# First batch's two-byte hash rows: eight table gathers replaced by TensorE products of ones and zeros

## The chip, the cores and the metric

One core of one Trainium2 chip runs the whole program. The metric is the device time of one execution in microseconds (us), as a median over several executions. Five engines run side by side: TensorE (PE, with its weight loads PEld), VectorE (DVE), ScalarE (ACT), GpSimd (POOL) and SyncE (SP, which here only issues transfers). They wait for one another through semaphores that the kernel writes by hand.

## The reference, cut to what matters

The model reads bytes `x` of shape (2, 1024) with values 0 to 63. Its first stage embeds each position by four hashes over the last 2, 4, 8 and 16 bytes; each hash picks one of 1,024 rows of 64 numbers in a table of its own. A softmax over the four rows, scored against a query, mixes them.

```python
for w in WINDOWS:                              # 2, 4, 8, 16
    acc = jnp.zeros_like(c); p = 1
    for j in range(w):
        acc = acc + _shift_right(c, j) * p
        p = p * BASE % HASH_MOD                # 257, 1024
    hs.append(acc % HASH_MOD)
...
scale_embeds = jnp.stack([hash_tables[s][hidx[:, :, s]] for s in range(len(WINDOWS))], axis=2)
q = byte_emb @ Wq + bq
scores = jnp.einsum('bte,btse->bts', q, scale_embeds) / jnp.sqrt(jnp.float32(E))
w = jax.nn.softmax(scores, axis=-1)
hash_feat = jnp.einsum('bts,btse->bte', w, scale_embeds)
```

A depthwise convolution, a gated linear recurrence with a small MLP, relative attention and a mixture of eight experts follow. They are not touched by the change.

## The kernel before

**Units.** The 2 x 1024 positions are worked in four units of 512: units 0 and 1 are the halves of batch 0, units 2 and 3 those of batch 1. A unit has four tiles of 128 positions.

**Hashes and gathers.** TensorE multiplies banded matrices with the transposed bytes (lines 1015 and 1016), VectorE masks the sums to row numbers `idx`, hash by hash (lines 650 and 651), and GpSimd then issues 64 indirect transfers (line 421): for each unit, each of the four hashes and each tile, one gather of 128 rows of 256 bytes into `emb` (shown as `prob`, whose memory it borrows). Semaphore `gathered0` to `gathered3` count 16 gathers per unit.

**TensorE's and VectorE's preparation.** SP issues the loads in a written order: bytes, `ident`, `band`, the bytes copied to 68 partitions (`ld_oh`, with the small `iota`), eight shifted rows (`ld_sh`), `emb3`, then the weights in two packs with their columns and rows (`ld_w`). VectorE makes one-hot rows of the bytes (line 657) and match features (line 659), then small tables (lines 666 to 702). TensorE multiplies two small tables (lines 1019 and 1021, the second of which waits for `ld_w`).

**The order of steps.** Every engine runs the same written list, `PROLOGUE`, and takes the steps that it has a part in. For each unit `windows` step 0 computes the scores (TensorE's query products, line 1035, for units 0 and 1 together ahead of unit 0; VectorE lines 715 to 719; ScalarE's Exp), `windows` step 1 the mix `hf` (lines 722 to 729), `hidden` the transposes of `hf` (line 1005), copies to `hfT`, the convolution (line 1052), its Silu `cf`, the product to `h` (line 1057) and its Silu `hT`. The list begins:

```python
PROLOGUE = (
    *(step for c in range(NC) for step in (
        ("windows", 0, c, 0), ("windows", 0, c, 1), ("hidden", 0, c, 0), ("hidden", 0, c, 1), ("hidden", 0, c, 2))),
    ("tail", 0, 0), ("tail", 0, 1), ("windows", 1, 0, 0), ("tail", 0, 2), ("windows", 1, 0, 1), ("tail", 0, 3),
```

So on every engine unit 0's last `hidden` step stands ahead of unit 1's first `windows` step. After both units `tail` of batch 0 starts. All of ScalarE's work is issued from line 440. Exp and Silu need different tables there; a change of table is an ACT_TABLE_LOAD.

Of the kernel before, what the change touches and what calls it, by code (L numbers as in the profile page):

```python
# [9 lines left out]
I32 = mybir.dt.int32  # L10
U16 = mybir.dt.uint16
U32 = mybir.dt.uint32
ALU = mybir.AluOpType
ACT = mybir.ActivationFunctionType
# [15 lines left out]
OFFSETS = (1, 2, 4, 8)  # L30
BASE, MOD = 257, 1024
KC = 4
SCH = 32
# [105 lines left out]
def constants():  # L139
# [5 lines left out]
    for k, w in enumerate(WINDOWS):  # L145
# [20 lines left out]
        "pair": pair.astype(np.float32).reshape(NE, NPAIR * P),  # L166
        "iota": np.arange(P, dtype=np.float32)[:, None],
        "keyrow": (keyrow.view(np.uint32) >> 16).astype(np.uint16),
# [26 lines left out]
def tower(nc, a):  # L195

    with ExitStack() as ctx:
# [16 lines left out]
        emb3 = sb("emb3", [E, V + H + E])  # L214
        iota = sb("iota", [P, 1])
        xi, xf = sb("xi", [B * NT, P], I32), sb("xf", [B * NT, P])
# [80 lines left out]
        spare = bias[:, 1].rearrange("p n h w -> p (n h w)").bitcast(I32)  # L297
        xrep, xsh = spare[0:V + NW, 0:B * T], spare[0:V + NW, B * T:2 * B * T]

        def c128(name):  # L300
# [30 lines left out]
        def _(sp):  # L331
# [6 lines left out]
            flat = a["x"].rearrange("b t -> (b t)").rearrange("(o n) -> o n", o=1)  # L338
            load("ld_oh", xrep, flat.to_broadcast([V + NW, B * T]))
            load("ld_oh", iota[:], a["iota"])  # L340
            sp.wait_ge(sem("xsh_set"), 1)
# [15 lines left out]
            for b in range(B):  # L357
# [15 lines left out]
                for c in range(NC):  # L373

                    i = b * NC + c
                    ns = slice(c * TC, (c + 1) * TC)
                    sp.wait_ge(sem("padded"), i + 1)
                    sp.wait_ge(sem("pad_zero"), b + 1)
                    sp.wait_ge(sem("padmid"), TC * (i + 1))
                    sp.dma_start(skew[b, ns].rearrange("n h p c -> p (n h) c"),  # L380
                                 bias[:, b, ns].rearrange("p n h c -> p (n h) c")).then_inc(sem(f"skew_out{c}"), 16)
                    if c == 0:
                        stack((1, 2))
                    sp.wait_ge(sem(f"skew_out{c}"), 16 * (b + 1))
                    for g in range(2):
                        half = bias[HALF * g:HALF * g + HALF, b, ns].rearrange("p n h w -> p (n h) w")
                        sp.dma_start(half[:, :, HALF * g:HALF * g + 2 * HALF], skewed(skew, b, ns, g)
                                     ).then_inc(sem(f"biased{i}"), 16)
# [11 lines left out]
        def _(pool):  # L400
# [15 lines left out]
            for i in range(B * NC):  # L416
                for k in range(NW):
                    if not i:
                        pool.wait_ge(sem("idx"), k + 1)
                    for n in range(i * TC, (i + 1) * TC):  # L420
                        pool.indirect_dma_start(emb[:, n, k, :], None, a["table"],  # L421
                                                bass.IndirectOffsetOnAxis(ap=idx[:, k, n:n + 1].bitcast(U32), axis=0)
                                                ).then_inc(sem(f"gathered{i}"), 16)
            n_corners = 0
            for b in range(B):
# [12 lines left out]
        def _(act):  # L438
# [5 lines left out]
            def windows(b, c, k):  # L444

                if k == 0:
                    i = b * NC + c
                    act.wait_ge(sem("sc_shift"), i + 1)
                    af(sc[:].rearrange("p n k -> p (n k)"), sc[:].rearrange("p n k -> p (n k)"), ACT.Exp, "sc_exp",
                       scale=E ** -0.5)  # L450
# [170 lines left out]
        def _(dve):  # L621
# [9 lines left out]
            def rsqrt(x, n):  # L631
# [4 lines left out]
                for _ in range(3):  # L636
# [10 lines left out]
                          ).then_inc(sem("xcol"), 1)  # L647
            for k in range(NW):
                dve.wait_ge(sem("pe_hash"), k + 1)
                link(v.tensor_copy(hi32[:, k, :], bank[4 + k][:, 0:B * NT]))  # L650
                v.tensor_scalar(idx[:, k, :], hi32[:, k, :], MOD - 1, k * MOD, ALU.bitwise_and, ALU.bitwise_or
                                ).then_inc(sem("idx"), 1)
            link(v.memset(states, 0.0))
            v.memset(bias[:, 0, :, :, 0:LPAD], 0.0).then_inc(sem("pad_zero"), 1)

            dve.wait_ge(sem("ld_oh"), 32)
            v.tensor_scalar(onehot[0:V, :], xrep[0:V, :], iota[0:V, :], None, ALU.is_equal).then_inc(sem("onehot"), 1)
            dve.wait_ge(sem("ld_sh"), 16 * 8)
            v.tensor_tensor(onehot[V:V + NW, :], xrep[V:V + NW, :], xsh[V:V + NW, :], ALU.is_equal
                            ).then_inc(sem("onehot"), 1)  # L660
            dve.wait_ge(sem("onehot"), 2)
            v.memset(bias[:, 1, :, :, 0:LPAD], 0.0).then_inc(sem("pad_zero"), 1)

# [41 lines left out]
            def windows(b, c, k):  # L705
# [4 lines left out]
                if k == 0:  # L710
                    dve.wait_ge(sem("pe_q"), i + 1)
                    if i:
                        dve.wait_ge(sem("hf"), i)
                    dve.wait_ge(sem(f"gathered{i}"), 16 * NW * TC)
                    link(v.tensor_tensor(prod[:], es, bank[i % 2 * 2][:, 0:TC * E].rearrange("p (n o e) -> p n o e", n=TC, o=1)
# [285 lines left out]
        def _(pe):  # L1001
# [10 lines left out]
            pe.wait_ge(sem("xcol"), 1)  # L1012
            for k in range(NW):
                o = bank[4 + k][:, 0:B * NT].rearrange("p (b n) -> p b n", b=B)
# [5 lines left out]
            pe.wait_ge(sem("ld_w"), 16 * 4)  # L1020
            mm(bank[2][0:E, 256:256 + NR], c64("wpos"), c64("encT"), start=True, stop=True).then_inc(sem("pe_tab"), 1)
            pe.wait_ge(sem("tab"), 20)
            pe.wait_ge(sem("onehot"), 2)
# [410 lines left out]
```

## Time and profile before

| | us |
|---|---|
| median of 3 runs | 402.44 (401.92 to 403.2) |
| the profiled execution, its own time | 404.34 |
| its span, first to last instruction | 402.5 |
| PE busy | 289.6 |
| DVE busy | 237.2 |
| ACT busy | 166.5 |
| POOL busy | 77.5 |

The profile shows one execution of its own. Starts count from the beginning of the span. A product of float32 matrices shows as two MATMUL records, so "x16" is eight products.

### The profile page before, as it was taken

The page shows a single profiled execution, that of the slowest core. Times are in us where ns is not written, and L with a number is a line of the kernel's source. Part 1 is how long each engine was busy: PE and PEld are TensorE (multiplying, and loading weights), DVE is VectorE, ACT ScalarE, POOL GpSimd, SP SyncE. Part 2 cuts the span into 40 slices and gives each one's busy share as a digit, 9 for nine tenths or more (in the row PEclk, how much of TensorE's full clock was granted, in tenths as well). Part 3 has the DMA queues.
Part 4 walks back from the last instruction along what each step waited for, and adds up shares of the span by engine and source line. Part 5 has one row for each costly group of instructions (what it writes and reads, how often), then busy time and mean ns, then how long its engine had stood idle before and what let it go on. Part 6 is the DMA issues. An engine that isn't in the chain of part 4 may idle for free.

```text
span 402.5 us, 4708 instructions
## 1 busy us (share of the span) xinstructions
PE 289.6 (72%) x1642; PEld 133.5 (33%) x1645; DVE 237.2 (59%) x681; ACT 166.5 (41%) x274; POOL 77.5 (19%) x86
## 2 busy tenths in 40 slices
PE   3014717644695787458669999999998798997984
PEld 3013201432243574236113343443344334432321
DVE  1487060796378693539995577668677511348453
ACT  0001403201744225324106466655764676574362
POOL 7777777770000001010101000000000000000000
PEclk9999955655989578959755799999999999999699
DMA  5711111110000079965998000000000000000011
GB/s 142 154 31 24 26 26 26 28 26 7 0 0 3 0 156 222 247 133 132 239 226 187 0 2 1 2 2 0 2 0 2 2 1 2 0 2 1 0 28 26
DMA packets 25095, 21.19 MB, mean 53 GB/s; under 512 B 4312, under 2 KB 21036, under 8 KB 25004
## 3 DMA queue, kind: packets, MB, share of 16 engines
q1 hardware_dynamic: 23024, 18.80, 21.3%
q0 software_dynamic: 2048, 2.10, 2.8%
q8 instruction: 13, 0.21, 0.2%
q14 instruction: 10, 0.08, 0.1%
HBM read 12.50 MB, written 8.39 MB: 52 GB/s over the span
## 4 chain that ended last, share of the span: by engine, by line
PE 46%; DVE 28%; POOL 8%; issue 8%; ACT 7%; DMA 2%; SPq 0%; DVEq 0%; ACTq 0%
PE ps L1202 8%; POOL prob L421 8%; PE ps L1236 7%; PE ps L1178 6%; PE ps L1005 3%; DVE mx L880 3%; PE ps L1217 2%; PE ps L1336 2%; PE ps L1208 2%; PE ps L1324 2%; PE ps L1139 2%; PE ps L1114 2%; DVE mx L878 2%; PE ps L1052 1%; DVE xn L789 1%
## 5 line engine op out<-in xcount | busy, mean ns | idle before, releaser
L440 ACT ACTIVATE prob<-ps 128x512 f32<-128x512 f32 x128 | 72.5, 595 | 44.6 <-PE ps L1202 39.3
L421 POOL DMA_INDIRECT prob<-in_table,idx x64 | 63.4, 991 | 20.6 <-issue 19.2
L878 DVE TENSOR_REDUCE mx<-ps 128x1 f32<-128x96 f32 (+6 forms) x56 | 36.7, 655 | 30.1 <-PE ps L1178 30.0
L1202 PE MATMUL ps<-qst,kst 102*128 102x512 bf16 (+9 forms) x232 | 50.4, 298 | 1.2 <-ACT prob L440 0.7
L1178 PE MATMUL ps<-kst,qst 96*128 96x512 bf16 x128 | 44.7, 438 | 8.6 <-DVE mx L884 8.6
L880 DVE TENSOR_REDUCE mx<-ps 128x1 f32<-128x864 f32 (+6 forms) x56 | 36.3, 649 | 6.8 <-PE ps L1178 6.8
L1236 PE MATMUL ps<-prob,vt 128*32 128x512 f32 x256 | 34.9, 618 | 0.0
L432 POOL COPY bias<-pend 64x1024 f32<-64x1024 f32 x4 | 4.1, 1029 | 116.3 <-DMA skewed<-bias 89.7
L440 ACT ACT_TABLE_LOAD x9 | 11.5, 1283 | 35.8 <-DVE sc L719 35.7
L1217 PE MATMUL ps<-ident,bias 128*128 128x128 f32 x64 | 19.5, 304 | 6.1 <-ACT prob L440 3.7
L1202 PEld LDWEIGHTS ps<-qst,kst 102*128 102x128 bf16 (+2 forms) x232 | 17.5, 99 | 18.1 <-ACT prob L440 10.2
L1178 PEld LDWEIGHTS ps<-kst,qst 96*128 96x128 bf16 x128 | 10.3, 102 | 37.1 <-DVE mx L884 23.4
L884 DVE CUSTOM_DVE_ANT_0 junk<-ps,bias 128x192 bf16<-128x192 f32 (+1 forms) x64 | 21.8, 340 | 0.0
L798 DVE TENSOR_TENSOR hT<-hT,act_s 128x512 f32<-128x512 f32 x12 | 8.5, 739 | 18.7 <-ACT act_s L440 18.7
L440 ACT ACTIVATE bias<-ps,fbi,fsc 128x512 f32<-128x512 f32 x22 | 16.0, 769 | 8.3 <-PE ps L1336 5.8
L440 ACT ACTIVATE qst<-ps 12x512 bf16<-12x512 f32 x16 | 9.4, 587 | 18.8 <-PE ps L1251 18.4
L1217 PEld LDWEIGHTS ps<-ident,bias 128*128 128x128 f32 x64 | 9.3, 145 | 18.8 <-ACT prob L440 10.7
L1114 PE MATMUL ps<-hT,w 128*128 128x512 f32 x24 | 13.3, 684 | 2.7 <-DVE hT L798 2.7
L1212 PE MATMUL ps<-ident,bias 128*32 128x32 f32 x112 | 14.3, 211 | 0.0
L1005 PE MATMUL ps<-ident,hf 128*64 128x128 f32 x16 | 3.8, 385 | 14.6 <-DVE hf L729 14.5
L440 ACT ACTIVATE hT<-ps,cols 128x512 f32<-128x512 f32 x8 | 5.9, 732 | 19.9 <-PE ps L1005 15.5
L1208 PE MATMUL ps<-ident,bias 128*32 128x32 f32 x112 | 14.1, 208 | 0.0
(217 smaller groups left out, 466.9 us busy)
## 6 DMA issues: line engine op xcount, KB each, us to landing
skewed<-bias SPq DMA_DIRECT2D x4, 1536.0 KB, 11.3
bias<-skewed SPq DMA_DIRECT2D x8, 512.0 KB, 7.5
query_key_parts<-part SPq DMA_DIRECT2D x6, 256.0 KB, 2.1
qst<-query_key_parts SPq DMA_DIRECT2D x12, 128.0 KB, 5.9
kst<-query_key_parts SPq DMA_DIRECT2D x12, 128.0 KB, 6.2
prob<-in_table,idx POOLq DMA_INDIRECT x64, 2.4
w<-in_w SPq DMA_DIRECT2D x1, 576.0 KB, 13.7
bias<-in_x SPq DMA_DIRECT2D x1, 544.0 KB
```

Source lines behind the costliest of these rows:

```text
L421: pool.indirect_dma_start(emb[:, n, k, :], None, a["table"], bass.IndirectOffsetOnAxis(ap=idx[:, k, n:n + 1].bitcast(U32), axis=0)).then_i ...
L440: nc.scalar.activation(out, in_, func, **kw).then_inc(sem(done), 1)
L878: v.tensor_reduce(mx[:, b, n, h, 0:1], s1024[:, 0:lo], AX.X, ALU.max)
L880: v.tensor_reduce(mx[:, b, n, h, 2:3], s1024[:, hi:T], AX.X, ALU.max)
L884: v.tensor_tensor_reduce(out=junk[:, i % 2, 0:hi - lo], in0=s1024[:, lo:hi], in1=bias[:, b, n, h, o:o + hi - lo], scale=1.0, scalar=-3.0e3 ...
L1005: return nc.tensor.transpose(out, in_, ident[0:n, 0:n])
L1114: mm(bank[tower_bank(b) + 1 - l % 2 + 2 * c], c128("mlp")[:, l * H:(l + 1) * H], hT[:, i * CT:(i + 1) * CT], start=True, stop=True).then_i ...
L1178: last = mm(bank[max_bank(u) + 2 * (i % 2) + a_], qst[0:NP6, b, h, n * P:(n + 1) * P], kst[0:NP6, b, h, a_ * 512:(a_ + 1) * 512], start=Tr ...
L1202: return mm(o[:, q0 - t0:q1 - t0], kst[0:rows_, b, h, k * P:(k + 1) * P], qst[0:rows_, b, h, q0:q1], start=start, stop=True, skip_group_ch ...
L1208: done = mm(o[0:EDGE, q:q + EDGE], bias[:, b, k - 1, h, EDGE + P:WIN], ident[:, P - EDGE:P], start=False, stop=True, skip_group_check=True)
L1217: mm(o[:, k * P - t0:(k + 1) * P - t0], bias[:, b, k, h, EDGE:EDGE + P], ident[:], is_transpose=True, start=True, stop=True, skip_group_ch ...
L1236: last = mm(bank[7][32 * h:32 * h + 32, :], vt[:, b, KEYS[u % NC][k], h, :], prob[:, ((u * NT + k) * NH + h) % RING, :], start=(k == 0), s ...
```

## The change

Since 257 is 256 + 1, the two-byte hash is (x[t] + x[t-1]) + 256 (x[t-1] mod 4), modulo 1024, and the first part is at most 126. Each row that it can name lies in the first 128 rows of one of four groups of 256. For batch 0 the change makes four arrays of ones and zeros, 128 x 1024 each (`hot2`), by comparing the hash with the row numbers of each group, and multiplies them with those 4 x 128 table rows (`tab2`): 32 float32 products. ScalarE copies the result out of PSUM into `emb`. The eight gathers of this hash in units 0 and 1 are dropped; batch 1 still gathers all four hashes. The hashes are worked in the order 1, 2, 3, 0. The clearing of the left pad of batch 0's `bias`, whose memory `hot2` borrows, moves from VectorE to GpSimd, behind its gathers.

```diff
@@ constants
-        "iota": np.arange(P, dtype=np.float32)[:, None],
+        "iota": np.arange(P, dtype=np.float32)[:, None] + np.float32(FOLD) * np.arange(4, dtype=np.float32),
@@ sync
-            load("ld_oh", xrep, flat.to_broadcast([V + NW, B * T]))
-            load("ld_oh", iota[:], a["iota"])
+            load("ld_all", xall, flat[:, 0:T].to_broadcast([P, T]))
+            load("ld_all", iota[:], a["iota"])
+            load("ld_tab2", tab2[:], a["table"][0:MOD, :].rearrange("(m s) e -> s m e", m=4)[0:P])
+            load("ld_oh", xrep[:, T:], flat[:, T:].to_broadcast([V + NW, T]))
@@ gpsimd
-                for k in range(NW):
+                for j, k in enumerate(HASHES[0:NW - 1] if i < NC else HASHES):
...
+            pool.wait_ge(sem("pe_hot2"), NC)
+            nc.gpsimd.memset(bias[:, 0, :, :, 0:LPAD], 0.0).then_inc(sem("pad_zero0"), 1)
@@ scalar, windows step 0
+                    if i == 0:
+                        for half in range(NC):
+                            act.wait_ge(sem("pe_hot2"), half + 1)
+                            af(emb[:, half * TC:(half + 1) * TC, 0, :],
+                               bank[4 + half][:, 0:TC * E].rearrange("p (n e) -> p n e", e=E), ACT.Copy, "emb2")
@@ vector
-            v.memset(bias[:, 0, :, :, 0:LPAD], 0.0).then_inc(sem("pad_zero"), 1)
-
-            dve.wait_ge(sem("ld_oh"), 32)
+            dve.wait_ge(sem("ld_all"), 32)
+            v.tensor_copy(idx2[:, 0:1], xall[:, 0:1])
+            link(v.scalar_tensor_tensor(idx2[:, 1:], xall[:, 0:T - 1], float(BASE), xall[:, 1:], ALU.mult, ALU.add))
+            link(v.tensor_scalar(idx2, idx2, MOD - 1, None, ALU.bitwise_and))
+            for m in range(4):
+                v.tensor_scalar(hot2[:, m, :], idx2, iota[:, m:m + 1], None, ALU.is_equal).then_inc(sem("hot2"), 1)
+
+            dve.wait_ge(sem("ld_oh"), 16)
@@ vector, windows step 0
-                    dve.wait_ge(sem(f"gathered{i}"), 16 * NW * TC)
+                    dve.wait_ge(sem(f"gathered{i}"), 16 * (NW if b else NW - 1) * TC)
+                    if not b:
+                        dve.wait_ge(sem("emb2"), c + 1)
@@ tensor, behind the small table products
             mm(bank[2][0:E, 256:256 + NR], c64("wpos"), c64("encT"), start=True, stop=True).then_inc(sem("pe_tab"), 1)
+            pe.wait_ge(sem("idx"), NW)
+            pe.wait_ge(sem("ld_tab2"), 16)
+            pe.wait_ge(sem("hot2"), 4)
+            for c in range(NC):
+                for n in range(TC):
+                    for m in range(4):
+                        last = mm(bank[4 + c][:, n * E:(n + 1) * E], hot2[:, m, (c * TC + n) * P:(c * TC + n + 1) * P],
+                                  tab2[:, m, :], start=(m == 0), stop=(m == 3))
+                last.then_inc(sem("pe_hot2"), 1)
+
             pe.wait_ge(sem("tab"), 20)
```

TensorE's list, from the two small table products to unit 0's convolution (`xcol,band` are the hash products, `qtab` the query products), before:

```order
9 L1016 MATMUL ps<-xcol,band 128x16
10 L1019 MATMUL ps<-emb 64x192
11 L1021 MATMUL ps<-w 64x61
12 L1035 MATMUL ps<-qtab,prob 128x64 x8
13 L1044 MATMUL ps<-prob,gtab 128x512
14 L1005 MATMUL ps<-ident,hf 64x128 x4
15 L1052 MATMUL ps<-hfT,cdiag 64x512 x2
```

and of the change:

```order
9 L1040 MATMUL ps<-xcol,band 128x16
10 L1043 MATMUL ps<-emb 64x192
11 L1045 MATMUL ps<-w 64x61
12 L1052 MATMUL ps<-tab,bias 128x64 x32
13 L1069 MATMUL ps<-qtab,prob 128x64 x8
14 L1078 MATMUL ps<-prob,gtab 128x512
15 L1029 MATMUL ps<-ident,hf 64x128 x4
```

The 32 new products (new line 1052) stand between the product that waits for the weights and the query products of units 0 and 1.

ScalarE's list from its beginning to the Exp of unit 1 (`sc` are the scores), before:

```order
1 L440 ACT_TABLE_LOAD
2 L440 ACTIVATE sc<-sc 128x16
3 L440 ACTIVATE hfT<-ps 64x512 x2
4 L440 ACT_TABLE_LOAD
5 L440 ACTIVATE cf<-ps,cols 64x512
6 L440 ACTIVATE hT<-ps,cols 128x512
7 L440 ACT_TABLE_LOAD
8 L440 ACTIVATE sc<-sc 128x16
```

and of the change:

```order
1 L452 ACT_TABLE_LOAD
2 L452 ACTIVATE prob<-ps 128x4x64 x2
3 L452 ACTIVATE sc<-sc 128x16
4 L452 ACTIVATE hfT<-ps 64x512 x2
5 L452 ACT_TABLE_LOAD
6 L452 ACTIVATE cf<-ps,cols 64x512
7 L452 ACTIVATE hT<-ps,cols 128x512
8 L452 ACT_TABLE_LOAD
9 L452 ACTIVATE sc<-sc 128x16
```

Two copies came in ahead of unit 0's Exp and behind the first table load. Unit 1's Exp stands behind unit 0's `hT` and a table load, as before.

## Rows read from the trace of the kernel before

**Rows 1.** The page: shares of the span, chain by engine.

```profile
span 402.5 us, 4708 instructions
PE 289.6 (72%) x1642; PEld 133.5 (33%) x1645; DVE 237.2 (59%) x681; ACT 166.5 (41%) x274; POOL 77.5 (19%) x86
...
PE 46%; DVE 28%; POOL 8%; issue 8%; ACT 7%; DMA 2%; SPq 0%; DVEq 0%; ACTq 0%
```

**Rows 2.** Chain that ended last, in order of time: start, us, what.

```profile
1.66 4.60 DMA band<-in_band
8.66 1.11 POOL prob L421
...
40.19 0.94 POOL prob L421
...
50.18 2.42 DMA prob<-in_table,idx
52.73 1.23 DVE prod L715
```

**Rows 3.** Timeline of unit 0: start, us, instruction, [idle before <- releaser].

```profile
32.71 1.22 DVE L715 TENSOR_TENSOR prod<-prob,ps 128x1024 f32<-128x1024 f32 x1 [0.21 <-DVE fbi L702]
...
35.68 1.28 ACT L440 ACT_TABLE_LOAD   x1 [35.68 <-DVE sc L719]
36.98 0.21 ACT L440 ACTIVATE sc<-sc 128x16 f32<-128x16 f32 x1
37.22 0.17 DVE L722 TENSOR_REDUCE sm<-sc 128x4 f32<-128x16 f32 x1 [1.62 <-ACT sc L440]
...
39.11 1.89 DVE L729 TENSOR_REDUCE hf<-prod 128x256 f32<-128x1024 f32 x1
...
41.05 1.06 PE L1005 MATMUL ps<-ident,hf 128*64 128x128 f32 x4 [6.03 <-DVE hf L729]
...
47.61 1.12 PE L1057 MATMUL ps<-cf,w 64*128 64x512 f32 x2 [0.77 <-ACT cf L440]
...
48.77 0.69 ACT L440 ACTIVATE hT<-ps,cols 128x512 f32<-128x512 f32 x1 [1.21 <-PE ps L1057]
...
49.48 1.28 ACT L440 ACT_TABLE_LOAD   x1
```

**Rows 4.** Timeline of unit 1, and the start of unit 2.

```profile
52.73 1.22 DVE L715 TENSOR_TENSOR prod<-prob,ps 128x1024 f32<-128x1024 f32 x1 [11.73 <-DMA prob<-in_table,idx]
...
55.65 0.22 ACT L440 ACTIVATE sc<-sc 128x16 f32<-128x16 f32 x1 [4.89 <-DVE sc L719]
55.90 0.17 DVE L722 TENSOR_REDUCE sm<-sc 128x4 f32<-128x16 f32 x1 [0.28 <-ACT sc L440]
...
57.78 1.89 DVE L729 TENSOR_REDUCE hf<-prod 128x256 f32<-128x1024 f32 x1
...
62.08 3.67 PE L1052 MATMUL ps<-hfT,cdiag 128*64 128x512 f32 x4 [1.29 <-ACT hfT L440]
...
66.52 2.07 PE L1057 MATMUL ps<-cf,w 64*128 64x512 f32 x2 [0.77 <-ACT cf L440]
...
80.69 1.22 DVE L715 TENSOR_TENSOR prod<-prob,ps 128x1024 f32<-128x1024 f32 x1 [0.24 <-DVE carry L756]
```

**Rows 5.** Timeline of TensorE, preparation to unit 1's query products.

```profile
21.77 0.47 PE L1021 MATMUL ps<-w 64*64 64x61 f32 x2 [2.38 <-DMA w<-in_w]
29.34 3.67 PE L1035 MATMUL ps<-qtab,prob 64*128 64x64 f32 x16 [7.10 <-DVE vbi L693]
32.95 2.07 PE L1044 MATMUL ps<-prob,gtab 68*128 68x512 f32 x2
...
43.40 3.44 PE L1052 MATMUL ps<-hfT,cdiag 128*64 128x512 f32 x4 [1.29 <-ACT hfT L440]
...
48.58 1.00 PE L1035 MATMUL ps<-qtab,prob 64*128 64x64 f32 x8
```

**Rows 6.** DMA issues: out<-in, KB each, median us from issue to landing.

```profile
bias<-skewed SPq DMA_DIRECT2D x8, 512.0 KB, 7.5
...
bias<-in_x SPq DMA_DIRECT2D x1, 544.0 KB
...
band<-in_band SPq DMA_DIRECT2D x1, 512.0 KB, 4.6
...
xi<-in_x SPq DMA_DIRECT2D x1, 8.0 KB, 1.7
```

**Rows 7.** Timeline of VectorE before the small tables.

```profile
11.89 1.79 DVE L654 MEMSET bias<- 128x2080 f32 x1 [0.50 <-DVE band L653]
...
18.10 1.44 DVE L657 TENSOR_SCALAR prob<-bias,iota 64x2048 f32<-64x2048 int32 x1 [4.41 <-DMA iota<-in_iota]
```

**Rows 8.** Busy time by stretch: PE, PEld, DVE, ACT, POOL, granted clock, DMA share, GB/s.

```profile
0.00:20.00 20.00, 4.78 (x19) 3.95 (x19) 6.36 (x14) 0.00 (x0) 15.07 (x23) 1.00 0.63 149
29.30:33.00 3.70, 3.66 (x17) 3.54 (x17) 2.97 (x17) 0.00 (x0) 2.83 (x3) 1.00 0.14 27
62.00:69.40 7.40, 5.78 (x10) 1.28 (x11) 0.00 (x0) 2.67 (x4) 5.57 (x7) 0.50 0.14 24
```

More of the change, by code:

```diff
@@ L31 @@
 BASE, MOD = 257, 1024
+HASHES = (1, 2, 3, 0)
+FOLD = MOD // 4
 KC = 4
@@ L214, in tower @@
         emb3 = sb("emb3", [E, V + H + E])
-        iota = sb("iota", [P, 1])
+        iota = sb("iota", [P, 4])
+        tab2 = sb("tab2", [P, 4, E])
         xi, xf = sb("xi", [B * NT, P], I32), sb("xf", [B * NT, P])
@@ L298, in tower @@
         xrep, xsh = spare[0:V + NW, 0:B * T], spare[0:V + NW, B * T:2 * B * T]
+        xall = spare[:, 0:T]
+        early = bias[:, 0].rearrange("p n h w -> p (n h w)")
+        hot2, idx2 = early[:, 0:4 * T].rearrange("p (m t) -> p m t", m=4), early[:, 4 * T:5 * T].bitcast(I32)
         def c128(name):
@@ L377, in _ @@
                     sp.wait_ge(sem("padded"), i + 1)
-                    sp.wait_ge(sem("pad_zero"), b + 1)
+                    sp.wait_ge(sem(f"pad_zero{b}"), 1)
                     sp.wait_ge(sem("padmid"), TC * (i + 1))
@@ L416, in _ @@
             for i in range(B * NC):
-                for k in range(NW):
+                for j, k in enumerate(HASHES[0:NW - 1] if i < NC else HASHES):
                     if not i:
-                        pool.wait_ge(sem("idx"), k + 1)
+                        pool.wait_ge(sem("idx"), j + 1)
+                    elif i == NC and not j:
+                        pool.wait_ge(sem("idx"), NW)
                     for n in range(i * TC, (i + 1) * TC):
@@ L647, in _ @@
                           ).then_inc(sem("xcol"), 1)
-            for k in range(NW):
-                dve.wait_ge(sem("pe_hash"), k + 1)
+            for j, k in enumerate(HASHES):
+                dve.wait_ge(sem("pe_hash"), j + 1)
                 link(v.tensor_copy(hi32[:, k, :], bank[4 + k][:, 0:B * NT]))
@@ L653, in _ @@
             link(v.memset(states, 0.0))
-            v.memset(bias[:, 0, :, :, 0:LPAD], 0.0).then_inc(sem("pad_zero"), 1)
-            dve.wait_ge(sem("ld_oh"), 32)
-            v.tensor_scalar(onehot[0:V, :], xrep[0:V, :], iota[0:V, :], None, ALU.is_equal).then_inc(sem("onehot"), 1)
+            dve.wait_ge(sem("ld_all"), 32)
[5 more added lines that the diff above has]
+            dve.wait_ge(sem("ld_oh"), 16)
+            v.tensor_scalar(onehot[0:V, :], xrep[0:V, :], iota[0:V, 0:1], None, ALU.is_equal).then_inc(sem("onehot"), 1)
             dve.wait_ge(sem("ld_sh"), 16 * 8)
@@ L661, in _ @@
             dve.wait_ge(sem("onehot"), 2)
-            v.memset(bias[:, 1, :, :, 0:LPAD], 0.0).then_inc(sem("pad_zero"), 1)
+            v.memset(bias[:, 1, :, :, 0:LPAD], 0.0).then_inc(sem("pad_zero1"), 1)
             dve.wait_ge(sem("ld_w"), 16 * 4)
@@ L1012, in _ @@
             pe.wait_ge(sem("xcol"), 1)
-            for k in range(NW):
+            for k in HASHES:
                 o = bank[4 + k][:, 0:B * NT].rearrange("p (b n) -> p b n", b=B)
```

## Prediction

> **What bounds the kernel now.** I read the page first [rows 1]: TensorE is the busiest engine, and GpSimd is only 19% busy, yet holds 8% of the chain that ended last. The chain in order of time says where [rows 2]: from 8.66 us it goes through GpSimd's gathers, one after another, until the 32nd lands at 50.18 + 2.42 = 52.60 and lets VectorE begin unit 1 at 52.73. Eight gathers fewer can therefore be worth something in this one place. From 40.19, where the 24th is issued, to 50.18, the 32nd, lie eight gathers and 9.99 us, 1.25 each.
>
> Then I read the timeline of both units. Unit 0 does not wait for gathers: VectorE starts it at 32.71, right behind its own preparation (idle 0.21) [rows 3]. Unit 1 waited 11.73 us on VectorE for the table rows [rows 4]. ScalarE's Exp for unit 1 ran at 55.65, after a wait for the scores that began when it had finished unit 0's `hT` (48.77 + 0.69) and the table load behind it (49.48 + 1.28 = 50.76). So a second bound lies 4.89 us behind the first: in ScalarE's list unit 1's Exp comes behind unit 0's `hT`. Whatever delays unit 0 pushes this one.
>
> **The change, part by part.**
>
> *Gathers.* With 24 instead of 32, unit 1's rows land at about 40.19 + 2.42 = 42.6, 10.0 earlier; unit 0's need 12 instead of 16 and never bound.
>
> *VectorE's additions.* A copy, a float op over 1,023 int32, a mask and four comparisons of 1,024 elements. Line 657 took 1.44 us for 2,048 elements of this kind [rows 7], so five of 1,024 take 0.72 each if halved, 3.6; the two-operand op is nearest to line 715's 1,024 elements, 1.22 [rows 3]; with gaps, some 5.2 us. It loses the 1.79 us clearing. Starting at 11.4 (11.89 less the 0.50 of idle time before the clearing) it ends near 17, and line 657 waited until 18.10 for its load anyway. Cover: the 4.41 us wait. If that cover is gone, VectorE still has 38.7 - 32.7 = 6 us in hand by the sum below. I count it at nothing. The clearing on GpSimd comes after its last gather and is wanted only before batch 0's attention bias leaves, tens of us later; without that cover it would cost about its 1.79.
>
> *When TensorE may start the products.* They stand behind line 1021, which waited for the weights until 21.77 [rows 5]; the ones and zeros are ready at 17, so the weights release them. The loads ahead of the weights change. New: 512 KB to 128 partitions, like `band`, 4.6 us to landing, of which a small transfer's fixed part must come off; and 128 KB in 512 pieces of 256 bytes, nearest to the bias loads with 1,024 pieces of 512 bytes, 7.5 us [rows 6]. I subtract 1.7, what the 8 KB of bytes took [rows 6], as the fixed part from both (band 2.9, pieces 5.8, half of it 2.9). Gone: half of the 68-partition load. It landed late, 18.10 [rows 7], against `band`'s landing at 1.66 + 4.60 = 6.26 [rows 2], so it took up to 11.8 and half of it is 5.9. Sum: +2.9 + 2.9 - 5.9 = -0.1. Bounds: if the table slice costs only its bytes (128 KB at band's pace, 0.7), -2.3. If all transfers share one pipe, the net 369.5 KB more (512 + 128 + 1.5 - 272) at the 149 GB/s of the first 20 us [rows 8] are +2.5. I take -0.1, the value from the closest shapes.
>
> The Trainium skill, "DMA: Bandwidth & Descriptors", on how many engines a DMA is split over, says that a transfer uses the largest number up to 16 that divides its outer dimension: 68 partitions give 4 engines, 128 give 16. By it the slowest four carry 17 x 4 KB + 8 x 4 KB + 8 KB = 108 KB where they carried 136 KB, and an estimate from 11.8 us for 136 KB is 2.4 us earlier; the rows agree in that 544 KB were so much slower than `band`'s 512. It would shift the sum by -2.3.
>
> *The products.* 32 products are 64 records. The same width (128 weights, 64 columns, float32) took 3.67 us for 16 records at 29.34, 0.229 each, and 1.00 for 8 at 48.58, 0.125 each [rows 5]. The first is the lower level, 1.2 GHz, although the page's clock reads 1.00 there [rows 8]: the product behind it, line 1044, took 1.03 a record, as line 1057's same 512 columns did (2.07 for two) in the stretch granted 0.50 [rows 4, 8]. So 3.7 us of just these products, back to back, did not raise the clock; four records of 512 columns over 3.44 us at 43.40 did, since line 1057 then took 1.12. I take the lower level throughout: 64 x 0.229 = 14.7 us. Bounds: 64 x 0.125 = 8.0 and 14.7.
>
> *Unit 0.* Products start at 21.77 + 0.47 - 0.1 = 22.1 and end at 36.8. Query products of unit 0, 8 records, 1.8: 38.65. VectorE starts unit 0 at 38.7 instead of 32.71: **+6.0 us**. ScalarE's second copy (near 0.4, at 36.9) lies beside them. Its first table load now precedes the copies, so the Exp follows the scores at once: -1.28. The Exp ran 35.68 - 32.71 = 2.97 after the start; then 41.67, scores back at 41.9, `hf` at 41.9 + 3.78 = 45.7 [rows 3].
>
> *Unit 1.* VectorE begins its scores at 45.75, 7.0 earlier than 52.73: gathers (42.6) are in. They are ready at 48.7. But ScalarE first has to finish unit 0: from `hf` (41.00) to the end of `hT` (49.46) it took 8.46, with line 1057 at the higher level, 1.12. With line 1052 starting elsewhere I take line 1057 at the lower, as in unit 1, 2.07: 9.41. So `hT` ends at 55.1, the table load at 56.4, Exp at 56.65, and `hf` of unit 1 comes 59.67 - 55.90 = 3.77 later [rows 4]: 60.4 instead of 59.67. The wait for gathers is gone, and ScalarE's wait for unit 0 stands in its place.
>
> **Sum:** +0.7 us. Behind `hf` of unit 1 the order and durations stay; unit 2 began behind VectorE's own work, not behind gathers (80.69, idle 0.24 [rows 4]), and unit 3 comes later still. The profiled execution took 404.34 (span 402.5 and 1.84 around it), which becomes 405.0; it lies 1.9 above the median, and the median of 402.44 becomes **403.1**. With line 1057 at the higher level the sum is -0.2, 402.2. About 0.3% (1.2 us) is what measurements of this kernel can tell from no change.
>
> **Rivals.**
>
> *TensorE speeds up during the products.* If half the records ran at 0.125: 32 x 0.229 + 32 x 0.125 = 11.3, query products 1.0; unit 0 starts at 34.5, 4.2 earlier than forecast, sum -3.5, 398.9. For it: 14 us of dense work is four times what the row shows. Against it: those 3.7 us changed nothing. Chance 0.12. The Trainium skill, "TensorE: Matmul & The Clock Gate", Part 1, says that sustained activity releases the throttle; by it this rival is what happens, and the row at 29.34 does not agree with that for these narrow products.
>
> *Loads arrive earlier.* The halved 68-partition load weighs more than the new ones: weights 1 to 2.3 us earlier, sum down to -1.5, 400.9. For it: that load was by far the slowest for its size. Against it: 512 pieces of 256 bytes are many. Chance 0.13. Line 657 would start before 18.10.
>
> *Loads arrive later; this ends on the slow side.* The weights land behind 369.5 KB more. At +2.5 unit 0 starts at 41.3, sum +3.3, 405.7; it decides once line 1021 starts later than 22.2 (0.5 more than now gives +1.2). For it: all loads share the engines. Against it: the slowest load is halved. Chance 0.13.
>
> *The forecast,* products at the low level, weights within 1 us of now: 0.62, own range 401.4 to 404.3.
>
> **How the numbers follow.** Faster by over 0.3% (below 401.2): the first rival and about half of the second: 0.20. Slower (above 403.65): the third rival and a quarter of the forecast, which sits 0.5 below that line: 0.29. Within: 0.51. The range 400.6 to 404.9 leaves out the first rival and the far end of the third, together under 0.2.
>
> **What would show it.** The table-slice products: 64 records, near 0.229 each, starting near 22.1. Line 715 of unit 0 near 38.7, idle before it ended by the query products. No wait of VectorE on gathers for unit 1; its scores near 45.8 and the Exp of unit 1 near 56.5, directly behind a table load, with VectorE waiting some 7 us for it. `hf` of unit 1 at 60.4. Wrong would be: records near 0.125 (unit 0 early, a gain of some us), weights at another time than 21.7, or unit 1's Exp ahead of that table load.

## The result and the profile after

The changed kernel takes 399.33 us (median of 20 runs, 393.18 to 402.3) against 401.94 us for the kernel before (20 runs in turn with it, 397.98 to 403.82). The ratio is 0.9882 with a 95% interval of 0.9846 to 0.9918: 1.2% faster, 4.7 us. Ratios here are taken from executions within 1.5% of each kernel's fastest, where only 9 of the changed kernel's 20 lie and all 20 of the kernel before. Over all 20 the means are 398.4 and 401.3, a difference of 2.8 us (0.7%), and the medians differ by 2.6. That the changed kernel is faster holds either way; by how much stays open between 0.7% and 1.2%. I had forecast 403.1 and no change that can be measured.

The page of the kernel after:

```profile
span 396.3 us, 4842 instructions
PE 302.8 (76%) x1706; PEld 146.1 (37%) x1709; DVE 239.7 (60%) x687; ACT 167.5 (42%) x276; POOL 73.5 (19%) x79
```

TensorE is busy 13 us longer and the program is shorter: shares say nothing here. The chain that ended last (start, us, what) now begins with the large weight pack, not with gathers [rows 2]:

```profile
9.03 9.10 DMA w<-in_w
18.64 13.84 PE ps L1052 x64
32.48 1.91 PE ps L1069 x8
34.41 1.23 DVE prod L739
```

The timeline gives the waits, which answer to [rows 3 to 5]. TensorE's preparation and unit 0:

```profile
18.17 0.47 PE L1045 MATMUL ps<-w 64*64 64x61 f32 x2 [3.72 <-DMA w<-in_w]
18.57 13.91 PE L1052 MATMUL ps<-tab,bias 128*128 128x64 f32 x64
...
34.41 1.22 DVE L739 TENSOR_TENSOR prod<-prob,ps 128x1024 f32<-128x1024 f32 x1 [4.87 <-PE ps L1069]
...
37.34 0.22 ACT L452 ACTIVATE sc<-sc 128x16 f32<-128x16 f32 x1 [4.43 <-DVE sc L743]
...
39.47 1.88 DVE L753 TENSOR_REDUCE hf<-prod 128x256 f32<-128x1024 f32 x1
```

Unit 0 starts at 34.41, 1.7 us later than before, behind its query products; the new products are 64 records of 0.217 us. Then unit 1 (still one timeline, new line 739 is old line 715, 1091 is 1057):

```profile
43.23 1.22 DVE L739 TENSOR_TENSOR prod<-prob,ps 128x1024 f32<-128x1024 f32 x1 [1.88 <-DMA prob<-in_table,idx]
...
45.94 0.17 DVE L743 TENSOR_TENSOR sc<-sc,sm 128x16 f32<-128x16 f32 x1
...
47.91 1.12 PE L1091 MATMUL ps<-cf,w 64*128 64x512 f32 x2 [0.77 <-ACT cf L452]
...
49.07 0.69 ACT L452 ACTIVATE hT<-ps,cols 128x512 f32<-128x512 f32 x1 [1.21 <-PE ps L1091]
49.77 1.28 ACT L452 ACT_TABLE_LOAD   x1
...
51.07 0.22 ACT L452 ACTIVATE sc<-sc 128x16 f32<-128x16 f32 x1
51.32 0.17 DVE L746 TENSOR_REDUCE sm<-sc 128x4 f32<-128x16 f32 x1 [5.20 <-ACT sc L452]
...
53.20 1.88 DVE L753 TENSOR_REDUCE hf<-prod 128x256 f32<-128x1024 f32 x1
```

VectorE's wait for gathers shrank from 11.73 us to 1.88, and a wait of 5.20 us for ScalarE took its place: the scores stood ready at 46.1, and the Exp ran at 51.07, back to back with unit 0's `hT` and the table load. `hf` of unit 1 ends at 55.08 instead of 59.67. That wait is the one forecast; the Exp runs 5.6 us and `hf` of unit 1 ends 5.3 us earlier than forecast. VectorE's short wait for gathers was not forecast: the rows landed near 43.2 (42.6 forecast), but VectorE was ready for them earlier than I had thought. It costs nothing, since ScalarE holds the Exp until 51.07 anyway.

The large weight pack in the list of DMA issues (KB, us from issue to landing), before and then after:

```profile
w<-in_w SPq DMA_DIRECT2D x1, 576.0 KB, 13.7
```

```profile
w<-in_w SPq DMA_DIRECT2D x1, 576.0 KB, 9.1
```

### The profile page after: what moved, and what is told of

Its sections match the earlier page's. It is cut to its first block, busy times and chain, and to the rows that moved or that the text cites. A ratio compares the mean times of both kernels' runs of the same rounds, so it can differ in the third digit from the quotient of the medians.

```text
span 396.3 us, 4842 instructions
## 1 busy us (share of the span) xinstructions
PE 302.8 (76%) x1706; PEld 146.1 (37%) x1709; DVE 239.7 (60%) x687; ACT 167.5 (42%) x276; POOL 73.5 (19%) x79
## 4 chain that ended last, share of the span: by engine, by line
PE 54%; DVE 27%; ACT 8%; issue 6%; DMA 2%; SPq 2%; DVEq 0%; ACTq 0%
PE ps L1236 8%; PE ps L1270 7%; PE ps L1212 6%; PE ps L1029 4%; PE ps L1052 3%; PE ps L1148 3%; DVE mx L904 3%; PE ps L1251 2%; DMA w<-in_w 2%; PE ps L1086 2%; PE ps L1370 2%; PE ps L1242 2%; SPq L339 2%; PE ps L1358 2%; DVE mx L902 2%
## 5 line engine op out<-in xcount | busy, mean ns | idle before, releaser
L452 ACT ACTIVATE prob<-ps 128x512 f32<-128x512 f32 (+1 forms) x130 | 73.3, 592 | 49.7 <-PE ps L1236 39.3
L431 POOL DMA_INDIRECT prob<-in_table,idx x56 | 57.5, 1027 | 17.7 <-issue 16.8
L1236 PEld LDWEIGHTS ps<-qst,kst 102*128 102x128 bf16 (+2 forms) x232 | 17.6, 99 | 18.1 <-ACT prob L452 10.3
L908 DVE CUSTOM_DVE_ANT_0 junk<-ps,bias 128x192 bf16<-128x192 f32 (+1 forms) x64 | 21.7, 339 | 0.0
L452 ACT ACTIVATE qst<-ps 12x512 bf16<-12x512 f32 x16 | 9.4, 588 | 18.8 <-PE ps L1285 18.4
L1148 PE MATMUL ps<-hT,w 128*128 128x512 f32 x24 | 15.3, 770 | 1.8 <-DVE hT L822 1.8
L1251 PEld LDWEIGHTS ps<-ident,bias 128*128 128x128 f32 x64 | 9.3, 145 | 18.8 <-ACT prob L452 10.7
L1029 PE MATMUL ps<-ident,xn 128*128 128x128 f32 (+1 forms) x32 | 7.0, 357 | 11.3 <-DVE xn L813 11.3
```

What stands on the lines that cost most here:

```text
L431: pool.indirect_dma_start(emb[:, n, k, :], None, a["table"], bass.IndirectOffsetOnAxis(ap=idx[:, k, n:n + 1].bitcast(U32), axis=0)).then_i ...
L452: nc.scalar.activation(out, in_, func, **kw).then_inc(sem(done), 1)
L908: v.tensor_tensor_reduce(out=junk[:, i % 2, 0:hi - lo], in0=s1024[:, lo:hi], in1=bias[:, b, n, h, o:o + hi - lo], scale=1.0, scalar=-3.0e3 ...
L1029: return nc.tensor.transpose(out, in_, ident[0:n, 0:n])
L1148: mm(bank[tower_bank(b) + 1 - l % 2 + 2 * c], c128("mlp")[:, l * H:(l + 1) * H], hT[:, i * CT:(i + 1) * CT], start=True, stop=True).then_i ...
L1236: return mm(o[:, q0 - t0:q1 - t0], kst[0:rows_, b, h, k * P:(k + 1) * P], qst[0:rows_, b, h, q0:q1], start=start, stop=True, skip_group_ch ...
```

## The experiments

**Which loads set the start of the products.** e1 cuts the 68-partition load of the kernel before, and nothing else.

```diff
-            load("ld_oh", xrep, flat.to_broadcast([V + NW, B * T]))
+            load("ld_oh", xrep[0:V], flat.to_broadcast([V, B * T]))
+            load("ld_oh", xrep[V:V + NW], flat.to_broadcast([NW, B * T]))
```

> The kernel before with one edit: the bytes go to 68 partitions in two transfers, 64 partitions and 4, instead of one. Theory (the 68-partition transfer runs on few of the DMA queues and holds back what is queued behind it there): line 1021, released by the weights at 21.77 us before, starts at 17 or earlier, and line 657 starts near 13 instead of 18.10. Rival (the bytes in front of the weights count, over one shared pipe): both stay within 0.5 us. On the time both expect no change (within 0.3%), since unit 1 waits for its gathers until 52.7 whatever the preparation does.

The timeline of TensorE and the list of issues of e1:

```profile
16.59 0.47 PE L1022 MATMUL ps<-w 64*64 64x61 f32 x2 [3.71 <-DMA w<-in_w]
```

```profile
w<-in_w SPq DMA_DIRECT2D x1, 576.0 KB, 8.1
```

The same bytes in two transfers bring the weights 5.2 us forward (21.77 to 16.59), and line 657 (658 here) starts at 13.35 instead of 18.10. The ratio is 0.9994 (0.9946 to 1.0042), no change, as both views expected: unit 0 now waits for its own gathers and starts at 33.11, unit 1 at 53.25.

```profile
33.11 1.22 DVE L716 TENSOR_TENSOR prod<-prob,ps 128x1024 f32<-128x1024 f32 x1 [5.64 <-DMA prob<-in_table,idx]
```

e2 puts the full 68-partition load back into the changed kernel; the copy for 128 partitions goes to free memory.

```diff
-        xall = spare[:, 0:T]
+        xall = early[:, 5 * T:6 * T].bitcast(I32)
...
-            load("ld_oh", xrep[:, T:], flat[:, T:].to_broadcast([V + NW, T]))
+            load("ld_oh", xrep, flat.to_broadcast([V + NW, B * T]))
```

> The changed kernel with one part undone: the bytes of both batches go to 68 partitions in one transfer again, beside the new 128-partition one. Theory (the halved 68-partition transfer brought the weights forward from 21.77 to 18.17): the small product that waits for the weights starts at 22 to 24 us, the 32 products and unit 0 follow 4 to 6 us later, hf of unit 1 ends at 59 to 61 and the time is 402 to 403, within 0.4% of the kernel before. Rival (the gain came from dropping gathers or from a clock that was up by chance): the time stays 1% below the kernel before.

Its timeline on TensorE and VectorE:

```profile
23.41 0.47 PE L1045 MATMUL ps<-w 64*64 64x61 f32 x2 [2.32 <-DMA w<-in_w]
```

```profile
39.66 1.22 DVE L739 TENSOR_TENSOR prod<-prob,ps 128x1024 f32<-128x1024 f32 x1 [6.51 <-PE ps L1069]
...
57.83 0.17 DVE L746 TENSOR_REDUCE sm<-sc 128x4 f32<-128x16 f32 x1 [8.24 <-ACT sc L452]
...
59.71 1.89 DVE L753 TENSOR_REDUCE hf<-prod 128x256 f32<-128x1024 f32 x1
```

The ratio is 1.0066 (1.0012 to 1.0119): with the gathers dropped and everything else in place, the kernel is slower than before, by a little more than I expected (0.4% at most). Against the changed kernel's profile the halved load alone is worth 23.41 - 18.17 = 5.2 us of start. All that the change adds in front of the weights costs 23.41 - 21.77 = 1.6 us.

e3 cuts the halved load of the changed kernel into 64 and 4 partitions (the edit of e1, with `[:, T:]`), and e12 does so too, and reads the table slice in 1 KB pieces (other rows of the table, so this is a test of the load alone).

```diff
-            load("ld_tab2", tab2[:], a["table"][0:MOD, :].rearrange("(m s) e -> s m e", m=4)[0:P])
+            load("ld_tab2", tab2[:], a["table"][0:4 * P, :].rearrange("(s m) e -> s m e", m=4))
```

> The changed kernel with its 68-partition transfer of batch 1's bytes cut into 64 and 4 partitions. Theory: the weights land before the ones and zeros are ready (15.4 us), the products start near 15.6 instead of 18.57, unit 0 near 31.5 instead of 34.41, and hf of unit 1 ends near 52.2 instead of 55.08: 2.9 us less than the changed kernel, ratio to the kernel before near 0.981. Rival (bytes over one shared pipe): products still start near 18.5 and the ratio is that of the changed kernel, 0.988.

> The kernel of e3 with the 128 KB table slice read as 128 pieces of 1 KB instead of 512 pieces of 256 bytes (other rows of the table, so the two-byte rows of batch 0 are not the right ones). Theory (the small pieces cost little: all new loads together cost 1.65 us): the small product that waits for the weights starts within 0.5 us of e3's 18.24. Rival (my estimate of 2.9 us for the pieces holds): it starts at 16 or earlier. On the time: no view, the products' start follows it.

TensorE's timeline of e3, then of e12:

```profile
18.24 0.46 PE L1046 MATMUL ps<-w 64*64 64x61 f32 x2 [6.72 <-DMA w<-in_w]
```

```profile
16.16 0.47 PE L1046 MATMUL ps<-w 64*64 64x61 f32 x2 [4.75 <-DMA w<-in_w]
```

Taken alone, both went against what I had written: e3 starts no earlier than the changed kernel (ratio 0.9917, 0.9882 to 0.9951), and e12 comes 2.1 us before e3 (ratio 0.986, 0.978 to 0.994, from two executions only). But each is one profile, and the experiments below repeat the same loads. Issue and landing of the large weight pack, from the timelines of SyncE and the lists of issues:

| loads ahead of the pack | profiles | issued at | lands at |
|---|---|---|---|
| full 68-partition load, none of the new ones | before, e6 | 8.02 to 8.16 | 21.7 to 21.8 |
| the same, cut in two | e1 | 8.46 | 16.6 |
| full 68-partition load and the new ones | e2 | 8.83 | 23.3 |
| halved load and the new ones | after, e4, e5, e7 | 8.86 to 9.12 | 18.1 to 19.3 |
| halved load cut in two, and the new ones | e3, e8, e9, e10, e11 | 9.45 | 15.7 to 18.9 |
| the same, table slice in 1 KB pieces | e12 | 9.46 | 16.2 |

With identical loads the landing moves by up to 3.2 us, and e12 lies inside the range of the five profiles that have the 256-byte pieces. So what the small pieces cost is not shown, and neither is that cutting the halved load wins nothing: its five profiles land at 17.2 on average, the four without the cut at 18.8. What stands is the large difference: a full 68-partition load ahead of the pack lands it 4 us or more later than a halved or a cut one does among the new loads. The rival of one shared pipe, by which bytes alone count, does not fit: e1 moves the pack by 5 us without changing a byte.

**What the products cost.** e4 leaves out 16 of the 32 products.

```diff
-                    for m in range(4):
+                    for m in (0, 3):
```

> The changed kernel with 16 of the 32 products left out (two of the four row groups), so the two-byte rows of batch 0 are incomplete. Theory (the products lie one to one on the path, at 0.217 us a record): they end near 25.5 us instead of 32.4, unit 0 then starts behind VectorE's own preparation near 29.6, 4.8 earlier, and the time falls by 4 to 5 us more, ratio 0.976 to 0.979. Rival (gathers still bound unit 1, which waited 1.88 us for them at 43.23): the time stays within 1 us of the changed kernel, ratio 0.986 to 0.990.

Its timeline on TensorE, then on VectorE:

```profile
19.02 0.47 PE L1045 MATMUL ps<-w 64*64 64x61 f32 x2 [3.45 <-DMA w<-in_w]
19.42 7.09 PE L1052 MATMUL ps<-tab,bias 128*128 128x64 f32 x32
```

```profile
35.00 1.88 DVE L753 TENSOR_REDUCE hf<-prod 128x256 f32<-128x1024 f32 x1
43.64 1.22 DVE L739 TENSOR_TENSOR prod<-prob,ps 128x1024 f32<-128x1024 f32 x1 [6.76 <-DMA prob<-in_table,idx]
...
47.09 0.17 DVE L746 TENSOR_REDUCE sm<-sc 128x4 f32<-128x16 f32 x1 [0.56 <-ACT sc L452]
```

With 6.8 us of products gone unit 0 starts 4.5 us earlier, at 29.95, now behind VectorE's own preparation, and `hf` of unit 1 ends at 50.86, 4.2 earlier than in the changed kernel. The ratio is 0.9811 (0.9745 to 0.9877), less of a gain than the 0.976 to 0.979 that I expected, and its interval overlaps the changed kernel's. So the trace shows the products on the path as far as VectorE's preparation lets unit 0 come forward; the time alone doesn't decide against the rival. Unit 1 is then held by gathers until 43.64, and VectorE waits only 0.56 us more for ScalarE.

e5 puts the 32 products ahead of the two small table products.

```diff
+            pe.wait_ge(sem("hot2"), 4)
+            for c in range(NC):
...
             pe.wait_ge(sem("ld_emb"), 32)
             mm(bank[2][0:V, 0:H + E], emb3[:, 0:V], emb3[:, V:V + H + E], start=True, stop=True)
...
-            pe.wait_ge(sem("hot2"), 4)
-            for c in range(NC):
...
             pe.wait_ge(sem("tab"), 20)
```

> The changed kernel with TensorE's 32 products put ahead of the two small table products, so that they no longer wait for the weights. Theory (the place behind the weights costs TensorE 3 us of start, but VectorE's preparation needs the small tables): products from 15.4 to 29.3 us, small tables at 30.2, VectorE's preparation 8.3 us behind them, unit 0 near 38.6 instead of 34.41, hf of unit 1 near 59.3, ratio to the kernel before 0.997 to 1.001. Rival (only the start of the products counts): unit 0 at 31.5 and a ratio near 0.981.

TensorE's timeline of e5:

```profile
15.65 13.89 PE L1048 MATMUL ps<-tab,bias 128*128 128x64 f32 x64 [6.46 <-DVE bias L676]
29.46 0.90 PE L1053 MATMUL ps<-emb 64*64 64x192 f32 x2
30.16 0.41 PE L1055 MATMUL ps<-w 64*64 64x61 f32 x2
36.16 3.67 PE L1069 MATMUL ps<-qtab,prob 64*128 64x64 f32 x16 [5.59 <-DVE vbi L715]
```

The products start 2.9 us earlier, and unit 0 starts 5 us later (39.56, behind VectorE's own work, 1 us later than expected): ratio 1.005 (1.0007 to 1.0092), slower than the 0.997 to 1.001 I expected. The order in TensorE's list is as much part of the gain as the load.

**ScalarE's list.** e6 and e7 make the same edit to the kernel before and to the changed one.

```diff
 PROLOGUE = (
-    *(step for c in range(NC) for step in (
-        ("windows", 0, c, 0), ("windows", 0, c, 1), ("hidden", 0, c, 0), ("hidden", 0, c, 1), ("hidden", 0, c, 2))),
+    ("windows", 0, 0, 0), ("windows", 0, 0, 1), ("hidden", 0, 0, 0), ("windows", 0, 1, 0), ("hidden", 0, 0, 1),
+    ("windows", 0, 1, 1), ("hidden", 0, 0, 2), ("hidden", 0, 1, 0), ("hidden", 0, 1, 1), ("hidden", 0, 1, 2),
```

> The kernel before with unit 1's scores and Exp moved ahead of unit 0's convolution on every engine. Theory (in the kernel before unit 1 is bound by its gathers): the Exp of unit 1 cannot run before 55.6 us, unit 0's Silu now queues behind it, unit 1's transposes come near 62.7 instead of 59.72, and the time rises by some 3 us, ratio 1.005 to 1.009. Rival (the list of ScalarE is the bound in both kernels): the time falls by 2 us or more.

> The same reordering on the changed kernel. Theory (with gathers dropped, unit 1's Exp waited from 46.1 to 51.07 us for unit 0's hT and a table load): the Exp of unit 1 runs near 46.3, hf of unit 1 ends near 50.2 instead of 55.08, unit 1's transposes start near 53.2 instead of 55.14 behind unit 0's hT, and the time falls by about 2 us against the changed kernel, ratio near 0.983. Rival (ScalarE's list costs nothing there): 0.988 or more.

ScalarE's timeline of e6, then of e7:

```profile
54.45 0.22 ACT L440 ACTIVATE sc<-sc 128x16 f32<-128x16 f32 x1 [12.24 <-DVE sc L719]
54.68 1.28 ACT L440 ACT_TABLE_LOAD   x1
55.98 0.68 ACT L440 ACTIVATE cf<-ps,cols 64x512 f32<-64x512 f32 x1
```

```profile
45.90 0.21 ACT L452 ACTIVATE sc<-sc 128x16 f32<-128x16 f32 x1 [1.04 <-DVE sc L743]
46.13 1.28 ACT L452 ACT_TABLE_LOAD   x1
```

In the kernel before the edit costs: ScalarE waits 12.24 us to run the Exp, whose scores wait for gathers, and unit 0's Silu stands behind it, ratio 1.0086 (1.0043 to 1.0128). In the changed kernel the Exp wait goes, `hf` of unit 1 ends at 49.92, but its transposes still start only at 54.61, because the product ahead of them in TensorE's list waits for unit 0's `hT`. The ratio, 0.987 (0.9809 to 0.9931), cannot be told from the changed kernel's, nor the two views from each other by it. Its profile had the weights 1.1 us later (19.31), which hides part of it. The two traces show the wait moved from gathers to ScalarE's list. That this wait costs time in the changed kernel is not shown by e7's time: with it gone, unit 1's transposes come only 0.5 us earlier (54.61 against 55.14).

**Towards a faster version.** e8 takes e3 and lets only what needs the large weight pack wait for it.

```diff
-            load("ld_w", w128[:], a["w128"])
+            load("ld_w128", w128[:], a["w128"])
...
-            pe.wait_ge(sem("ld_w"), 16 * 4)
+            pe.wait_ge(sem("ld_w"), 16 * 3)
```

> The changed kernel with the transfer of batch 1's bytes cut into 64 and 4 partitions, and the largest weight pack on a semaphore of its own that TensorE's small product and VectorE's first tables do not wait for. Theory: that product starts by 16 us instead of 18.17, the 32 products follow at once (ones and zeros ready at 15.4), unit 0 starts near 32.2 instead of 34.41, and the time falls by 2.2 us against the changed kernel, ratio near 0.983. Rival (the wait was for the columns and rows, not the pack): product still at 18 and ratio 0.988.

Its timeline on TensorE:

```profile
14.14 0.46 PE L1048 MATMUL ps<-w 64*64 64x61 f32 x2 [2.08 <-DMA rows<-in_rows]
15.47 13.89 PE L1055 MATMUL ps<-tab,bias 128*128 128x64 f32 x64 [0.87 <-DVE bias L678]
```

The small product no longer waits for the large pack, which rules out the rival. Unit 0 starts at 31.29 and the ratio is 0.9807 (0.9753 to 0.986; median 393.56 us of 6 runs): faster than the kernel before, and by point value than the changed one, though the two intervals overlap slightly. Its profile does not show a gain of that size by the start of unit 2 (74.22 against 74.50), because unit 1's line 1057 fell on the lower clock level there.

e9 is e8 with the reordering. e10 is e8 with bf16 products and VectorE's expert factors moved behind unit 0's mix; e11 is e10 with the reordering.

```diff
+            link(v.tensor_copy(tabp[:, 0], tab2[:]))
+            link(v.tensor_tensor(tab2[:], tab2[:], tabp[:, 0], ALU.subtract))
+            link(v.tensor_copy(tabp[:, 1], tab2[:]))
+            v.tensor_tensor(tabp[:, 2], tab2[:], tabp[:, 1], ALU.subtract).then_inc(sem("tabp"), 1)
...
-                    for m in range(4):
+                    for m, part_ in ((m, k) for m in range(4) for k in range(3)):
...
+                    if not i:
+                        expert_columns()
```

> The kernel of e8 with the reordering of e7: unit 1's scores and Exp ahead of unit 0's convolution. Theory (in e8 unit 1's scores begin at 42.76 us, held by gathers, so its Exp cannot run before 45.7 and now holds unit 0's Silu, ready at 44.4): unit 0's cf starts near 47.2, unit 1's transposes near 52.6 instead of 53.3, and the time falls by at most 1 us against e8, ratio 0.978 to 0.981. Rival (both gains add in full): 4 us below the changed kernel's 0.988, near 0.974.

> The kernel of e8 with the ones and zeros in bf16 and the table rows split into three bf16 parts that add up to them (96 products of one record each instead of 64 records), and the twelve-column expert factors, 3.2 us of VectorE's preparation, moved behind unit 0's mix. Theory (a record of these products takes what its weight load takes, 0.214 us for 128 float32 columns, half of it for bf16): 96 records take 10 to 11 us from 17.4, unit 0 starts near 29.7 instead of 31.29 and the time falls by 1.6 us against e8, ratio near 0.977. Rival (a record's time is not that of its weight load): 96 x 0.217 = 20.8 us, unit 0 near 40 and a ratio above 1.

> The kernel of e10 with the reordering of e7 as well. Theory: unit 1's gathers (scores from 42.8 us) now hold the Exp and with it unit 0's Silu, so that what e10 won by an earlier unit 0 is lost again: unit 1's transposes near 52.6 against 51.7 in e10, and it is no faster than e10 (ratio 0.978 to 0.981). Rival (ScalarE's list is the only bound): 2 us faster than e10.

TensorE's timeline of e9, then of e10:

```profile
47.96 2.07 PE L1094 MATMUL ps<-cf,w 64*128 64x512 f32 x2 [3.10 <-ACT cf L453]
...
52.68 1.06 PE L1032 MATMUL ps<-ident,hf 128*64 128x128 f32 x4
```

```profile
16.96 4.93 PE L1065 MATMUL ps<-tabp,bias 128*128 128x64 bf16 x96 [1.38 <-DVE bias L684]
27.83 3.67 PE L1082 MATMUL ps<-qtab,prob 64*128 64x64 f32 x16 [5.94 <-DVE vbi L724]
...
51.89 1.06 PE L1042 MATMUL ps<-ident,hf 128*64 128x128 f32 x4 [2.58 <-DVE hf L764]
```

e9's transposes moved as expected (to 52.68), but its ratio, 0.9892 (0.9836 to 0.9948), lies above the 0.978 to 0.981 I expected and is no gain on e8. e10's products took 4.93 us, half of what I expected; the query products then wait for VectorE's tables, unit 0 starts at 29.84, and the ratio is 0.981 (0.9744 to 0.9876), like e8 and short of the 0.977 I expected. e11 has its transposes at 53.12, 1.2 later than e10, and 0.9843 (0.978 to 0.9906), not faster. So in both pairs the reordering wins nothing once gathers hold the Exp. By point value e8 and e10 are the best versions that compute the whole result; nothing here tells them apart, and the intervals of e7 and e11 overlap theirs.

## Why the prediction was wrong, step by step

| step | forecast | measured | difference |
|---|---|---|---|
| small product behind the weights starts | 21.67 | 18.17 | -3.5 |
| 64 records | 14.7 | 13.84 | -0.9 |
| unit 0 starts | 38.7 | 34.41 | -4.3 |
| `hf` to `hT` of unit 0 | 9.41 | 8.41 | -1.0 |
| `hf` of unit 1 ends | 60.4 | 55.08 | -5.3 |

**The step that failed is "when TensorE may start the products".** I set the new loads at +2.9 (512 KB) and +2.9 (table slice) against -5.9 for the halved load, and took -0.1; it was -3.6, and -2.4 to -3.6 by the landings in the four profiles with these loads. e2 against the changed kernel measures the halving at -5.2 (-4.1 at the least, against e7), so that term was about right or a little large. e2 against before measures all additions at +1.6 instead of +5.8: that is the term that was mis-sized. How the 1.6 divides between the 512 KB and the 256-byte pieces is not shown. I had priced each transfer as if it stood alone in the way. There was room beside the slow load, as the first 10 us show (busy time by engine, granted clock, DMA share, GB/s), before and then after:

```profile
0.00:10.00 10.00, 3.88 (x17) 3.67 (x17) 1.50 (x9) 0.00 (x0) 7.27 (x15) 1.00 0.54 142
```

```profile
0.00:10.00 10.00, 3.88 (x17) 3.66 (x17) 2.52 (x11) 0.00 (x0) 7.72 (x16) 1.00 0.61 183
```

The DMA engines were 54% busy before; the added bytes went through at 183 GB/s. The changed kernel went the way of my second rival ("loads arrive earlier"), past the far end that I allowed it (-3.6 against -2.3 us of start); the cheaper records and line 1057 added 1.9 us. Unit 0's start, 34.41, is by coincidence that of my first rival (34.5); the record time tells the two apart. The Trainium skill, "DMA: Bandwidth & Descriptors", section "Why a DMA increments its semaphore by 16 and not by 1", on how many engines a DMA is split over, gave the right direction: by it the 68-partition load runs on 4 engines, and e1, which only cuts it into 64 and 4 partitions, moved the weights by 5.2 us. The estimate from it was -2.4, the measured value -3.6.

**Right: the products stay at the lower level.** 0.217 us a record over 13.9 us, the same in the first half and the second, and the query products behind them took 0.229 (32.41, 3.67 us for 16). The first rival did not happen. The Trainium skill, "TensorE: Matmul & The Clock Gate", Part 1, has sustained activity release the throttle; for these narrow float32 products the trace does not agree. The size was 0.9 us off in all: I priced the records by the 64-row query products. Lines 1015 and 1016 of the kernel before, with 128 x 128 float32 weights like the new ones, would have been nearer: each two records start 0.43 us after the two before, 0.215 a record.

```profile
7.18 0.59 PE L1015 MATMUL ps<-xcol,band 128*128 128x16 f32 x2
7.61 0.59 PE L1016 MATMUL ps<-xcol,band 128*128 128x16 f32 x2
```

**Right: the wait that takes the place of the one removed.** Unit 1's Exp behind unit 0's `hT` and a table load (51.07, directly behind 49.77 + 1.28) is what the chain shows, and e6 and e7 show that this order did not hold the Exp before and does now. Behind it the next bound lies only 0.5 us away, in TensorE's list, as e7 showed.

**Half right: line 1057's level.** I took the lower for unit 0; it ran at the higher in the profiles of before, after, e4 and e12 (1.12) and at the lower in the ten others (2.07). It is one microsecond that falls either way, and that it fell well in the changed kernel's profile is luck.

**Wrong by omission: behind unit 1.** From the end of `hf` of unit 1 to the start of unit 2 VectorE took 21.0 us before (59.67 to 80.69), 19.4 after (55.08 to 74.50), and 19.4 in e1 (60.22 to 79.61), which has the kernel before's work there. So 1.6 of the profiled spans' 6.2 us are not the change's. In the kernels with the old order of steps the stretch has just these two values: 19.4 where unit 1's line 1057 took 1.12, 20.9 to 21.2 where it took 2.07 (before, e8, e10). What is left of the 6.2 is 4.6. That it agrees with the 4.7 of the ratio is partly luck: from the start of unit 2 to the end of the program the profiled execution took 321.8 us before and after alike, but between 316.7 and 323.1 in the others, more than the whole gain.

The first 80 us of each profile, in the order of the ratio:

| kernel | `hf` of unit 1 ends | unit 2 starts | ratio |
|---|---|---|---|
| e6 (reordered) | 58.48 | 82.31 | 1.0086 |
| e2 | 61.60 | 81.02 | 1.0066 |
| e5 | 61.48 | 80.92 | 1.005 |
| before | 59.67 | 80.69 | 1 |
| e1 | 60.22 | 79.61 | 0.9994 |
| e3 | 56.40 | 75.84 | 0.9917 |
| e9 (reordered) | 49.73 | 72.28 | 0.9892 |
| after | 55.08 | 74.50 | 0.9882 |
| e7 (reordered) | 49.92 | 74.12 | 0.987 |
| e12 | 53.34 | 72.75 | 0.986 |
| e11 (reordered) | 50.17 | 74.01 | 0.9843 |
| e4 | 50.86 | 70.27 | 0.9811 |
| e10 | 51.84 | 73.01 | 0.981 |
| e8 | 53.27 | 74.22 | 0.9807 |

The start of unit 2 separates the kernels that are no faster (79.6 and later) from those that are (75.8 and earlier). Within the second group it does not order them, and their ratios' intervals overlap in most pairs.

## What to carry to other kernels

When a change puts work behind a load, look at the shape of every transfer ahead of that load, not only at its bytes: one slow transfer can be the whole price, and a change that happens to shorten it can turn a loss into a gain. Price transfers that share queues together, check whether the stretch has room, and profile the same loads more than once before a difference of two microseconds is read as a price. And when a wait is removed, read who comes next in each in-order list: the same reordering cost 0.9% in one kernel and nothing measurable in the other.

## What the runs showed of the hardware

- A copy of the bytes to 68 partitions in one transfer held a 576 KB load behind it to 13.7 us from issue to landing (13.6 in e6); as 64 and 4 partitions, 8.1 (e1).
- With the same loads ahead of it that 576 KB load landed anywhere from 6.2 us (e11) to 9.4 us (e10) after its issue.
- Products of 128 x 128 weights with 64 columns took 0.217 us a record in float32 and 0.051 in bf16 (96 in 4.93 us, e10, during which the clock rose). An exact float32 product by three bf16 parts took 4.9 us instead of 13.9 for the same 32 tiles.
- By the end of those bf16 products the clock had risen, which it had not in 13.9 us of the float32 ones. The stretches of e10 (PE, PEld, DVE, ACT, POOL, granted clock, DMA share, GB/s) show 82 records in the first 4.30 us (0.052 each), 18 in the 0.59 us of work behind them (0.033 each), and a granted clock of 0.51 after 24.7; for it to fall there, it had to be at the higher level before:

```profile
17.00:21.30 4.30, 4.30 (x82) 4.30 (x83) 3.77 (x3) 1.50 (x2) 3.57 (x2) 1.00 0.22 41
21.30:24.70 3.40, 0.59 (x18) 0.47 (x15) 3.23 (x12) 0.55 (x2) 2.63 (x3) 1.00 0.14 29
24.70:30.00 5.30, 2.17 (x10) 2.17 (x11) 2.90 (x16) 0.00 (x0) 4.08 (x5) 0.51 0.13 26
```

  It was down again before the float32 query products, so nothing was won by it. The 1.00 that a profile shows ahead of the first change of clock does not mean the higher level: the query products of the kernel before ran at 0.229 us a record under it, against 0.125 later [rows 5, 8].
